# A graph network's tile loop: a shorter first turn written out, a sixth gate for the gathers, and masks compared by one instruction each

## The edit

The masks are compared by one instruction over 25 blocks of 128 instead of 25 instructions; the block numbers are copied to PSUM once for it. The gate at group 13 of a turn asks for group 18 of the turn before, and a new gate at group 19 asks for its last group. The first turn of a layer's tile loop is written out and picks 35 tiles instead of 42; the next two turns pick 42 each, and the last one 28 instead of 21. The picks thus run 14 tiles ahead of the sums after the first turn, and the last turn spreads them as if it had 35.

```diff
-GATES = {0: 1, 2: 3, 4: 7, 8: 12, 13: TURN - 1}
+GATES = {0: 1, 2: 3, 4: 7, 8: 12, 13: 18, 19: TURN - 1}
...
+FIRST = 35
+CARRY = LEAD + FIRST - PE_TURN
...
+        blk0 = bank(7, P, NB, P + G)
...
-            def add_up(l, i, tiles):
+            def add_up(l, i, k0, tiles):
...
                 for n in range(tiles):
-                    pick_tile(l, i, LEAD + n, n > 0)
-                    scatter((n + 1) * (TURN * G) // PE_TURN - G // 2)
-                turn_picked(l, i, LEAD + tiles - 1)
-                scatter(tiles * (TURN * G) // PE_TURN)
-                apply_weights(l, i, LEAD + tiles - 1)
+                    pick_tile(l, i, k0 + n, n > 0)
+                    scatter((n + 1) * (TURN * G) // max(tiles, FIRST) - G // 2)
+                turn_picked(l, i, k0 + tiles - 1)
+                scatter(tiles * (TURN * G) // max(tiles, FIRST))
+                apply_weights(l, i, k0 + tiles - 1)
                 scatter(TURN * G)
...
-                with pe.Fori(0, NIT - 1) as i:
-                    add_up(l, i, PE_TURN)
-                add_up(l, NIT - 1, PE_TURN - LEAD)
+                add_up(l, 0, LEAD, FIRST)
+                with pe.Fori(0, NIT - 2) as i:
+                    add_up(l, i + 1, CARRY, PE_TURN)
+                add_up(l, NIT - 1, CARRY, PE_TURN - CARRY)
...
+            order.step(V.tensor_copy(blk0, iota_blk[:]))
...
-                        for b in range(NB):
-                            last = V.tensor_scalar(mask_wide[:, k % 2, b, :], src_in_sb[:, k % 2, :], iota_blk[:, b:b + 1], None,
-                                                   ALU.is_equal)
-                        last.then_inc(masks_made, 1)
+                        V.tensor_tensor(mask_wide[:, k % 2], src_in_sb[:, k % 2, :].unsqueeze(1).to_broadcast([P, NB, P]),
+                                        blk0.unsqueeze(2).to_broadcast([P, NB, P]), ALU.is_equal).then_inc(masks_made, 1)
...
-                if not isinstance(i, int) or i > 0:
+                if not isinstance(i, int) or i + turn > 0:
                     act.wait_ge(sums_ready, ((l + 1) * NIT + i + turn - 1) * TURN + PE_GROUP[n] + 1)
...
-                with act.Fori(0, NIT - 1) as i:
-                    for k in range(LEAD, LEAD + PE_TURN):
-                        place_tile(l, i, k)
-                for k in range(LEAD, PE_TURN):
+                for k in range(LEAD, LEAD + FIRST):
+                    place_tile(l, 0, k)
+                with act.Fori(0, NIT - 2) as i:
+                    for k in range(CARRY, CARRY + PE_TURN):
+                        place_tile(l, i + 1, k)
+                for k in range(CARRY, PE_TURN):
                     place_tile(l, NIT - 1, k)
```

More of the change, by code:

```diff
@@ L84 @@
 POOL_TILES = [[u for u in range(G) if u not in PE_TILES[j]] for j in range(TURN)]
-assert PE_TURN % 2 == 0 and PE_TURN % MASKS == 0 and RING <= TURN * G
+FIRST = 35
+CARRY = LEAD + FIRST - PE_TURN
+assert CARRY > 0 and PE_TURN % 2 == 0 and PE_TURN % MASKS == 0 and RING <= TURN * G
 PREFIX_DONE, LOOP_DONE, W1_TURNED, W1_PRODUCTS, KEYS_TURNED, LAST_DONE = 1, 2, 3, 4, 6, 7
```

## What the kernel has to compute

```python
h = jnp.maximum(_layernorm(x, axis=-1), 0.0)
x = x + _L0_gnn_ref(h, src, dst, edge_type_8, edge_weight1, ...)
h = jnp.maximum(_layernorm(x, axis=-1), 0.0)
x = x + _L1_gnn_ref(h, edge_index, edge_attr_16, ...)

# _L0_gnn_ref
proj = jnp.einsum('ni,rio->rno', feat, weight)
m = (proj[etype, edge_src] + h_bias) * attention
agg = jax.ops.segment_sum(m, edge_dst, num_segments=feat.shape[0])
return agg + feat @ loop_weight

# one of the five layers of _L1_gnn_ref (self loops are added to the edges)
edge_emb = (edge_attr_full @ eW.T + eb).reshape(-1, HEADS, C)
xt = x @ W
x_j = xt[src_f].reshape(-1, HEADS, C) + edge_emb
x_i = xt[dst_f].reshape(-1, HEADS, C)
alpha = (jnp.concatenate([x_i, x_j], axis=-1) * att[None]).sum(-1)
alpha = jax.nn.leaky_relu(alpha, NEG_SLOPE)
a = softmax of alpha over the edges of a target node
out = jax.ops.segment_sum(x_j * a[..., None], dst_f, num_segments=N)
return out.mean(axis=1) + b
```

## The kernel as it stood

| | |
|---|---|
| time, median of 3 runs | 7405.3 us (7400.83 to 7418.59) |
| the profiled execution | 7409.16 us, span 7407.5 us |
| TensorE (PE) busy | 5540.9 us, 75% |
| GpSimd (POOL) busy | 5016.0 us, 68% |
| VectorE (DVE) busy | 4650.4 us, 63% |
| ScalarE (ACT) busy | 1327.1 us, 18% |
| mean granted clock of TensorE | 0.778 |

### Its profile

The page is one execution under the profiler, slowest core; times in us unless marked ns, Lnnn a source line. Parts: engine busy times, 40 slices in busy tenths (PEclk is TensorE's granted clock), DMA queues, the critical chain, the costliest instruction groups (busy, mean ns, idle before and its releaser), DMA issues.

```text
span 7407.5 us, 169604 instructions
## 1 busy us (share of the span) xinstructions
PE 5540.9 (75%) x54847; PEld 4777.2 (64%) x54848; DVE 4650.4 (63%) x15857; ACT 1327.1 (18%) x3093; POOL 5016.0 (68%) x5334
## 2 busy tenths in 40 slices
PE   4655555344444589996799976999968999679997
PEld 3544444344444568885688865788856888568886
DVE  8555554899999764445844457544567444584445
ACT  0000000244444111120111210211101112111111
POOL 0777775777776565776747767657766577674775
PEclk9555555555555689996899977999868999689997
DMA  4222224466666656774567746677655677466775
GB/s 85 64 71 72 71 69 118 136 198 201 200 197 200 196 175 219 235 239 138 169 222 232 238 152 189 201 222 234 218 147 173 221 234 240 137 177 215 232 234 170
DMA packets 895692, 1322.10 MB, mean 178 GB/s; under 512 B 394310, under 2 KB 585312, under 8 KB 893679
## 3 DMA queue, kind: packets, MB, share of 16 engines
q1 hardware_dynamic: 516758, 531.39, 23.0%
q10 hardware_dynamic: 215617, 528.74, 22.3%
q0 software_dynamic: 162656, 253.67, 13.9%
HBM read 1123.94 MB, written 189.31 MB: 177 GB/s over the span
## 4 chain that ended last, share of the span: by engine, by line
POOL 34%; DVE 21%; issue 20%; PE 19%; DMA 4%; DVEq 1%; ACT 0%; SPq 0%; POOLq 0%; ACTq 0%
POOL ring L583 23%; POOL slots L553 11%; DVE mask_wide L1461 9%; PE ps L941 8%; PE ps L919 4%; DVE sj_part L1543 2%; DVE picked_n L1537 2%; PE ps L957 1%; PE ps L1044 1%; DMA hi_hot_n<-hihot_dram 1%; PE ps L950 1%; DVE ps L1598 1%; DMA onehot<-onehot_dram 1%; PE ps L1065 1%; PE ps L1079 1%
## 5 line engine op out<-in xcount | busy, mean ns | idle before, releaser
L583 POOL DMA_INDIRECT ring<-tab,idx_stage x3320 | 3219.5, 970 | 1004.4 <-issue 1002.4
L941 PE MATMUL ps<-h_parts,x_masks 128*128 128x192 bf16 x14000 | 1464.3, 251 | 0.0
L919 PE MATMUL ps<-sums_in,onehot 128*128 128x100 f32 x8320 | 1163.6, 290 | 165.8 <-DVE sums_in L1645 130.6
L1626 DVE TENSOR_TENSOR sums_in<-ea_in_sb,ps 128x256 f32<-128x256 f32 x520 | 219.9, 423 | 1582.5 <-PE ps L919 1230.9
L919 PEld LDWEIGHTS ps<-sums_in,onehot 128*128 128x128 f32 x8320 | 1074.1, 204 | 190.9 <-issue 188.1
L941 PEld LDWEIGHTS ps<-h_parts,x_masks 128*128 128x128 fp8e4 x14000 | 1108.3, 99 | 121.3 <-issue 5.3
L583 POOL DMA_INDIRECT area<-tab,idx_stage x832 | 819.9, 986 | 251.1 <-issue 250.8
L553 POOL DMA_INDIRECT slots<-payload,pos x806 | 799.7, 992 | 235.0 <-issue 223.4
L877 PE MATMUL ps<-nothing 128*128 128x1 bf16 x1407 | 245.8, 175 | 734.1 <-DVE ea_turned L1425 315.3
L941 PE MATMUL ps<-h_parts,last_mask 128*128 128x192 bf16 x7000 | 724.5, 248 | 0.0
L877 PEld LDWEIGHTS ps<-nothing 128*128 128x128 bf16 x1407 | 161.9, 115 | 867.3 <-DVE ea_turned L1425 345.9
(11 more groups left out here) (303 smaller groups left out, 7256.3 us busy)
## 6 DMA issues: line engine op xcount, KB each, us to landing
onehot<-onehot_dram SPq DMA_DIRECT2D x520, 512.0 KB
x_masks<-mask_dram ACTq DMA_DIRECT2D x550, 400.0 KB
last_mask<-mask_dram ACTq DMA_DIRECT2D x275, 400.0 KB
mask_dram<-mask_sb ACTq DMA_DIRECT2D x168, 400.0 KB
lo_hot_n<-lohot_dram SPq DMA_DIRECT2D x260, 256.0 KB
onehot_dram<-area ACTq DMA_DIRECT2D x104, 512.0 KB, 3.4
ring<-tab,idx_stage POOLq DMA_INDIRECT x3320
row_in<-rows_dram SPq DMA_DIRECT2D x75, 704.0 KB
```

The source lines that it names most:

```text
L583: pool.indirect_dma_start(ring_rows[:, starts[j] + n, :], None, table, bass.IndirectOffsetOnAxis(ap=idx_stage[:, t:t + 1], axis=0),).then_ ...
L919: return nc.tensor.matmul(ps[:].rearrange("p k c -> p (k c)")[:, bass.ds(off, sums_in.shape[1])], onehot, sums_in, start=False, stop=True, ...
L941: mm = nc.tensor.matmul(pe_rows(k), masks_sb[k % MASKS][:, b, :], h_parts[:, :, b, :], start=(b == 0), stop=(b == NB - 1), skip_group_chec ...
L1626: V.tensor_tensor(edge_sums[:, :, :, 0:EF], ea_in_sb[:, q, :].rearrange("p (t f) -> p t f", t=G).unsqueeze(2) .to_broadcast([P, G, HEADS, ...
```

## On the chip

New time over old: 0.973, so faster.

The changed kernel takes 7211.1 us (7194.9 to 7214.9, 4 runs) beside 7405.6 us before: a ratio of 0.973, 95% interval 0.9716 to 0.9745, or 194.5 us less. The profiled execution has a span of 7207.6 us and a mean granted clock of 0.795 (before 0.778).

A forecast was written before the change was run, and what follows sets the result against it. GpSimd's gathers were to bound the relation stage after the change and TensorE the layers' loops; 30 us plus 190 us (38 per layer) made 220 us, so 7185 us, 7120 to 7270 eight times in ten.

The forecast's parts named there:

- The relation stage would get about 30 us shorter: Relation stage: masks cost 0.75 us less each, 127 us in all, but GpSimd's gathers end about 2390 us; 30 us won.
- The 46 us wait of GpSimd per layer would go: Layer loop: GpSimd's 46.1 us wait for staged indices of the first turn's last group disappears in each layer.
- Seven tiles fewer, 3 us each: First turn of a layer's loop: seven tiles fewer, about 3 us each, bring the groups forward.
- TensorE would bound the loop next: Layer loop: once GpSimd's wait is gone, TensorE, whose work is only moved, sets the loop's length.
- its idle time would go, 38 us per layer: Layer loop: of TensorE's 41 us idle time, 38 us per layer are won, 190 us in all.
- 41 us of idle time in four windows: Layer loop, 2710 to 3400 us: TensorE idles 0.2, 5.6, 7.0 and 28.2 us.
- The way to the other side: Relation stage: long compare takes twice the time per element, 6.8 us per mask, 430 us more; 7645 us; slower 0.05.

## Looking back

### Why the prediction held in its sum, and where its steps missed

The main cause first. About three quarters of the 194.5 us come from the five layers, where two limits stood behind each other in a layer's tile loop and both were moved. GpSimd's gathers had waited 46 us in the middle of each loop for indices that the last group of the first turn stages; with the gate split in two, that wait is gone. TensorE's order of work, next in line, was evened out by moving seven tiles from the first turn to the last. Without the shorter first turn the kernel takes 7250.0 us, without the new gate 7283.5 us, with neither (the masks alone) 7355.0 us, and with both 7211.1 us. The remaining 51 us are the masks' (7406.1 to 7355.0 us; by the interval of the ratio, 41 to 65 us).

In the kernel before, the two limits lay close together. GpSimd ended its gathers 696 us into the loop and the loop ended 10 us later, at 705 us; with GpSimd's wait taken away and all 42 tiles in the first turn, TensorE still took 686 us. Here is what each part did, as means of five layers:

| | last gather ends | first turn's last group staged | loop ends |
|---|---|---|---|
| before | 696 us | 176 us | 705 us |
| shorter first turn, old gates | 681 us | 161 us | 690 us |
| new gates, 42 tiles in the first turn | 651 us | 177 us | 686 us |
| both | 646 us | 164 us | 676 us |

Where the loop ends 10 us after the last gather, GpSimd sets the end; where it ends 30 us or more after it, TensorE and its loads do. With the old gates the gathers only profit by the 15 us that the first turn gets shorter. With the new gates they are done early, and then moving TensorE's work counts: the loop ends another 11 us sooner. With 21 tiles in the last turn TensorE still waited there for rows that VectorE had yet to weigh, 49.3 us over five layers; with 28 tiles these waits are 13.4 us, so part of the moved work falls into time in which TensorE had stood idle.

Step by step:

- **The relation stage would get about 30 us shorter, because GpSimd's gathers bound it after the masks: the limit was right, the size too small (47 us in the traces, 51 us in the times).** The mask costs 3.48 us, as worked out from two shorter instructions of the same form. In the Trainium skill, the page "VectorE: DVE Perf Modes", in its perf-mode tier table, has `tensor_tensor` with any operand in PSUM at one element per cycle; the trace agrees, 3480 ns for 3200 elements, 1.09 ns each with the fixed part. Comparing only 13 of the 25 blocks, at 1.88 us, did not shorten the kernel (7218.2 us): the gathers bound the stage. The end of the masks lay 42 us after the last gather before and lies 11 us after it now, which is the 30 us of the forecast. Two things were not forecast. The gathers themselves ran through in 1064 us instead of 1075 us. And they began 5 us earlier in the trace; that is not the change's, since in the trace of the kernel before with half of each one-hot load, whose relation stage is untouched, they began 6 us earlier as well (1304.7 against 1310.6 us).
- **The 46 us wait of GpSimd per layer would go: right.** All such waits fell from 377.0 to 123.5 us. The new gates alone do that (139.7 us are left with 42 tiles in the first turn); the shorter turn alone leaves 36 us of each wait.
- **Seven tiles fewer, 3 us each, would bring the first turn's groups 21 us forward: a good half of it.** The last group is staged 12 us sooner with both parts of the change, and 15 us with the old gates. The price per tile was about right: where only half the bytes of each one-hot load are moved, the turn ends 19 us sooner (156 us, against 175 us in the kernel before with the same half loads). The rest went into waiting for those loads, which the prediction did not look at: in the first turn these waits rose from 0.5 to 6.7 us per layer.
- **TensorE would bound the loop next: right; that its idle time would go, 38 us per layer: the step that missed.** The layers won 144/5 = 29 us each, and of that only 18 us are idle time. The forecast read 41 us of idle time in four windows of the first layer's loop as lost to the gathers. These two lines sum the loops of all five layers, before and after (all in us; PE is TensorE's busy time):

```profile
sum 3527.21, PE 3309.52 PEld 2879.19 DVE 1703.33 ACT 628.41 POOL 2369.32; mean PE 661.90 PEld 575.84 DVE 340.67 ACT 125.68 POOL 473.87
```

```profile
sum 3378.71, PE 3252.50 PEld 2820.77 DVE 1695.59 ACT 628.20 POOL 2374.12; mean PE 650.50 PEld 564.15 DVE 339.12 ACT 125.64 POOL 474.82
```

With TensorE's waits put beside them, a mean loop is made up like this:

| TensorE in one loop, mean of five layers | before | after |
|---|---|---|
| busy | 661.9 us | 650.5 us |
| waits for weighted rows | 26.1 us | 2.7 us |
| waits for one-hot loads | 6.7 us | 16.6 us |
| pauses where a turn jumps back | 9.4 us | 4.7 us |
| other idle time | 1.3 us | 1.2 us |
| the loop | 705.4 us | 675.7 us |

So of the 43.5 us of idle time before, 26 us were waits for weighted rows, and 23 of these went: 16 with the new gates alone, the others with the shorter turn. Three other terms were not in the forecast.

The first is the wait for loads. A group's one-hot tiles, 512 KB, are loaded into one of two buffers, and that load starts only when the last matmul of the group two before it is done. When TensorE waits less for the gathers, it meets the load: with the new gates alone these waits come to 73.0 us over five layers, with the shorter turn alone to 80.3 us, with both to 83.2 us, and before to 33.6 us. The timeline of the changed kernel, TensorE and the queue of SyncE, shows one such meeting:

```profile
2705.19 0.33 SPq L712 DMA_DIRECT2D onehot<-onehot_dram  x1
...
2709.01 1.28 PE L922 MATMUL ps<-sums_in,onehot 128*128 128x100 f32 x10
...
2711.95 0.46 PE L922 MATMUL ps<-sums_in,onehot 128*128 128x100 f32 x2 [1.65 <-DMA onehot<-onehot_dram]
```

The load that was issued at 2705.19 us, right after a group's last matmul, arrives at 2711.95 us, and TensorE has stood for 1.65 us. With half the bytes per load the changed kernel took 7117.8 us, 93 us less, while the kernel before took 7399.7 us with the same halving, within the noise of its 7404.8 us without it. So this wait was hidden behind the gathers before the change and is one that the change uncovered.

The second is a pause at the start of the second and third turn, where TensorE's loop jumps back. TensorE waits there for nothing that the profile shows, so not for the gathers either. The first turn is written out now, and one of the two pauses is left. These are the lists of waits before and after, over five layers (total us, times, longest):

```profile
PE ps L877 <- issue: 47.2, 11, 5.0
```

```profile
PE ps L880 <- issue: 23.7, 5, 5.1
```

Both kernels that had only one part of the change keep the written-out turn. No run had it without the rest, so its own share of the 144 us is not shown.

The third is the clock. TensorE is busy for 11.4 us less per loop on the same work, at a mean granted clock of 0.95 before and 0.98 after; the forecast put this at nothing. It is over a third of what a loop won.

- **The way to the other side, a compare at twice the time per element, did not come about:** 1.04 ns per further element held from 200 to 3200 elements.

The forecast gain of 220 us against 194.5 us is thus two misses that partly cancel: 38 us per layer where the runs show 29, and 30 us for the masks where the runs show 51. That the sum came so near is in part luck, the more so as 11 of the 29 us came by the clock. What stays open is how the loop goes with a third buffer for the one-hot tiles; that was not tried.

### What to carry to other kernels

When an engine's wait is taken away, look for the engine that ends next and for its own loads before counting the win: idle time of the second engine is not all owed to the first. Two changes that each move one of two level limits are worth testing together and one by one, as here the gate alone had 105 us and the shorter turn alone 71.5 us, where both together won 144 us in the layers. Take the times of two kernels from the same event and from every repetition of a loop: a theory that the shorter turn stages its groups no sooner was built on one layer and two different starts, and it fell (161 us against 176 us in the mean).

### What the runs showed of the hardware

GpSimd's gathers are lengthened by one certain instruction of VectorE. In the relation stage of the kernel before, 59 of 783 gathers took over 1.05 us, where the median is 0.945 us, and every one of them overlapped the compare that makes the 128x1024 fp8 one-hot; the 119 gathers that overlapped it took 1.10 us on average, the others 0.95 us. Two of them in the timeline of before, GpSimd's and then VectorE's:

```profile
1498.97 1.22 POOL L583 DMA_INDIRECT area<-tab,idx_stage  x1 [0.30 <-issue]
...
1510.54 1.27 POOL L583 DMA_INDIRECT area<-tab,idx_stage  x1 [0.30 <-issue]
```

```profile
1499.32 0.74 DVE L1431 TENSOR_SCALAR lo_hot<-lo_in_sb,iota_col 128x1024 fp8e4<-128x1024 bf16 x1
1510.95 0.74 DVE L1431 TENSOR_SCALAR lo_hot<-lo_in_sb,iota_col 128x1024 fp8e4<-128x1024 bf16 x1
```

Both gathers end 0.12 to 0.13 us after the compare that began inside them. So it is with all 36 gathers into which that compare began within the first 0.45 us: each ended 0.12 to 0.13 us after it. Where the compare had begun 0.25 to 0.73 us ahead of the gather, the gather ended 0.80 to 0.82 us after the compare. That compare passes 1024 elements in 0.74 us, more than one per 1.04 ns. In the Trainium skill, the page "SBUF — State Buffer", section "Who interferes with whom", says that a VectorE instruction in a mode that uses both of its ports contends with GpSimd for the port pair that they share, and that whichever comes first holds the pair for its whole instruction while the other is blocked. The trace agrees in that a gather never finishes inside such a compare that began early in it; that the compare runs in that mode, no run shows.

With the masks in one instruction such long gathers fell to 17 of 784 (masks alone) and 32 of 783 (whole change), and the mean gather from 974 to 958 ns, which over 783 gathers is 12 us, about the 11 us by which the gathers ran through sooner. With 13 of the 25 blocks compared they were 53 again, and the gathers ran through in 1071 us. No run tried this by itself.

TensorE's granted clock was lower where TensorE had stood idle. Every record of it in these traces is one of two levels, 0.50 (1.2 GHz) or 1.00 (2.4 GHz), and a mean lies between. The pause of 4.56 us at the start of the second turn, which ended at 2894.94 us in the first layer before, has the lower level in the window around its end and the upper one behind it (us, busy time of PE, PEld, DVE, ACT and POOL, granted clock, DMA share, GB/s):

```profile
2893.00:2899.00 6.00, 4.06 (x27) 3.84 (x28) 2.86 (x13) 0.00 (x0) 4.52 (x5) 0.50 0.36 101
2899.70:2905.00 5.30, 5.30 (x56) 4.53 (x55) 0.00 (x0) 1.10 (x4) 4.07 (x5) 1.00 0.64 176
```

In the last stretch of the first layer's loop, where TensorE waited for the gathers and idled 28.2 of 170 us, the mean was 0.90 before; in the last stretch of that loop after, it idled 10.3 of 155 us at 0.97.

```profile
3183.00:3338.00 155.00, 144.68 (x1348) 126.48 (x1347) 84.79 (x372) 25.45 (x91) 93.90 (x101) 0.97 0.68 215
```

The mean clock of a loop of the second layer rose from 0.95 to 0.99, and over the whole span the mean one-hot matmul fell from 290 to 281 ns on the page of the profile.
